# Making the identity on GpSimd and sending the second convolution's weights dense

## The chip, the cores and the metric

One Trainium2 chip, all 8 cores. Each core works on 4 of the 32 images and on nothing else; nothing is passed between cores. The metric is the device time in microseconds of the slowest core. A profile shows one execution on the slowest of its cores (here core 6), in microseconds from the start of its span.

## The reference

A ShuffleNet block on x of shape (32, 56, 56, 512), all in fp32:

```python
h = group_conv1x1(x, w1, b1)                      # 8 groups, 64 -> 16 channels each: 512 -> 128
h = relu(bn(h, bn1)); h = channel_shuffle(h, 8)
h = bn(depthwise3x3(h, dw_w, dw_b), bn2); h = bn(h, bn3)
h = bn(group_conv1x1(h, w2, b2), bn4)             # 8 groups, 16 -> 64 channels each: 128 -> 512
return relu(x + h)
```

## The kernel before

A core reads its 4 images once (25.7 MB) and writes them once (25.7 MB), channels on the partitions. The images are cut into 18 chunks of 7 or 14 rows (`CHUNKS`); a chunk is four slices of 128 channels, a 14-row chunk 1568 KB. x_sb has room for 14 chunks of 14 rows: chunks 0 to 14 have places of their own, chunks 15 to 17 take the places of chunks 0, 1 and 2 once these are stored. The result of a chunk is written over its x and stored from there.

For a chunk, TensorE does the first convolution into a pair of PSUM banks (`conv1`, L472), ScalarE writes relu of it, with the first batch norm, into r_sb (`relu_r`, L325). For a group of one or two chunks, ScalarE or VectorE multiplies by the centre tap and adds a column `beta` (`centre`, L335 and L411), then VectorE adds the other eight taps (L427) into s_sb. For each slice of 128 channels ScalarE puts x plus a column `bias4` into a pair of PSUM banks (`seed`, L345), TensorE adds the second convolution (`conv2`, L482), and ScalarE writes the relu over x (`relu_x`, L355). `TURNS` is the order written out by hand in which TensorE and ScalarE go through this: conv1 of chunks 0, 1 and 2, then ("w2", 0), then conv1 of chunk 3, then the four slices of chunk 0, and so on; seeds are made two turns ahead.

The turn ("w2", 0) makes the weights of the second convolution. They hold the fourth batch norm's scale, which the kernel works out itself, so they are the product of two 128x128 matrices for each slice: the weights laid out wide with zeros, and a diagonal matrix with the scales (`scale_w2`, L462, four matrix products, each two instructions in the trace); ScalarE copies the product to w2_sb (`copy_w2`, L321) and that copy sets w2_ready.

Two transfers bring constants. `consts` (128 x 171 columns, 85.5 KB, L264) holds w1 and 43 columns of parameters. `outer` (128 x 640 columns, 320 KB, L268) holds a 128x128 identity and the second weights already spread wide. `outer` and the diagonal lie in x_sb at the place of chunk 14, which is loaded only when w2_ready is set (L271).

All transfers are on SyncE's queue, in this order: consts, chunks 0, 1, 2, outer, chunks 3 to 13, a wait for w2_ready, chunk 14, the stores of chunks 0 to 3 (each waits for `out_ready` from ScalarE, L261), the loads of chunks 15 to 17 (each waits until the chunk that it displaces is stored, L256), the stores of chunks 4 to 17, and at the end a wait for every store (L279). Chunks from 9 on are stored in halves, the last one in quarters of 196 KB.

GpSimd (L282 to L314) fills a row of zeros (L294), waits for consts, makes two small differences (L296, L297), waits for VectorE's `taps_ready`, makes `beta` in five small steps (L301 to L305) and `scale4` (L308), waits for outer (L309), multiplies the identity by each of the four scale columns (L311), and makes `bias4` (L313, L314). VectorE makes the other scales (L387 to L408) from consts.

Of the kernel before, what the change touches and what calls it, by code (L numbers as in the profile page):

```python
# [7 lines left out]
ALU = mybir.AluOpType  # L8
# [3 lines left out]
P = 128  # L12
IMAGES, H, W, C = 32, 56, 56, 512
CORE_IMAGES = IMAGES // CORES
GROUPS = 8
B = C // 4
KC = C // P
CIN, MID = C // GROUPS, B // GROUPS
# [27 lines left out]
PAIRS = 4  # L46
# [16 lines left out]
O_B, O_G4, O_B4, O_M4 = (V4 + KC * k for k in range(1, 5))  # L63
N_PAR = V4 + KC * 5
N_VAR = 3 + KC
CONST_COLUMNS = KC * 2 * MID + N_PAR


def pixels(c):

    return (CHUNKS[c][2] - CHUNKS[c][1]) * W
# [21 lines left out]
def displaced(c):  # L93

    lo, hi = PLACE[c], PLACE[c] + KC * pixels(c)
    return [b for b in range(RESIDENT) if PLACE[b] < hi and lo < PLACE[b] + KC * pixels(b)] if c >= RESIDENT else []
# [6 lines left out]
def group_of(c):  # L103
    return next(g for g in range(N_GROUPS) if c in chunks_of(g))
# [44 lines left out]
def store_parts(c):  # L149

    if c == N_CHUNKS - 1:
        return [(k, k + 1) for k in range(KC)]
    return [(0, KC)] if c < N_CHUNKS // 2 else [(0, KC // 2), (KC // 2, KC)]


def build(nc, x, consts, outer, out):
    ctx = ExitStack()
    with ctx:
        def sb(name, shape, dtype=FP32):
            return ctx.enter_context(nc.sbuf_tensor(name, shape, dtype))  # L160

        def sem(name):
            return ctx.enter_context(nc.semaphore(name))
# [3 lines left out]
        s_sb = sb("s_sb", [P, S_RING, max(map(len, map(chunks_of, range(N_GROUPS)))) * MAX_N])  # L167
        const_sb = sb("const_sb", [P, CONST_COLUMNS])
        w1_sb = const_sb[:, 0:KC * 2 * MID].rearrange("p (k m) -> p k m", k=KC)
        par = const_sb[:, KC * 2 * MID:CONST_COLUMNS]  # L170
        only_early = x_sb[:, PLACE[RESIDENT - 1]:PLACE[RESIDENT - 1] + KC * pixels(RESIDENT - 1)]
        outer_sb = only_early[:, 0:P + C]
        ident = outer_sb[:, 0:P]
        w2_sb = sb("w2_sb", [P, C])
        diagonal = only_early[:, P + C:P + 2 * C].rearrange("p (k n) -> p k n", k=KC)
        zeros = s_sb[0:1, S_RING - 1, 0:C // 2].bitcast(BF16)
# [8 lines left out]
        ps = ctx.enter_context(nc.psum_tensor("ps", [P, 8, C], FP32))  # L185

        loaded = [sem(f"loaded{c}") for c in range(N_CHUNKS)]
        stored = [sem(f"stored{c}") for c in range(N_CHUNKS)]
        consts_in, outer_in = sem("consts_in"), sem("outer_in")
        filled = sem("filled")  # L190
        sqrt_in, sqrt_done = sem("sqrt_in"), sem("sqrt_done")
        prep, prep4 = sem("prep"), sem("prep4")
        bn1_ready = sem("bn1_ready")
# [17 lines left out]
        def dram(buf, c, lo=0, hi=KC):  # L211

            whole = buf[first_pixel(c) * C:(first_pixel(c) + pixels(c)) * C].rearrange("(p f) -> p f", p=P)
            return whole[:, lo * pixels(c):hi * pixels(c)]

        def on_chip(c, lo=0, hi=KC):
            return x_sb[:, PLACE[c] + lo * pixels(c):PLACE[c] + hi * pixels(c)]
# [4 lines left out]
        def bank(t, h):  # L222

            return ps[:, 2 * (t % PAIRS) + h, 0:HALF]
# [27 lines left out]
        @block.sync  # L252
        def _(sp):
            def load(c):
                for b in displaced(c):
                    sp.wait_ge(stored[b], 16 * len(store_parts(b)))  # L256
                sp.dma_start(on_chip(c), dram(x, c)).then_inc(loaded[c], 16)  # L257

            def store(c):
                for lo, hi in store_parts(c):  # L260
                    sp.wait_ge(out_ready, c * KC + hi)  # L261
                    sp.dma_start(dram(out, c, lo, hi), on_chip(c, lo, hi)).then_inc(stored[c], 16)

            sp.dma_start(const_sb[:, :], consts).then_inc(consts_in, 16)  # L264
            load(0)
            load(1)
            load(2)
            sp.dma_start(outer_sb[:, :], outer).then_inc(outer_in, 16)  # L268
            for c in range(3, RESIDENT - 1):
                load(c)  # L270
            sp.wait_ge(w2_ready, 1)  # L271
            load(RESIDENT - 1)
            for c in range(N_CHUNKS):
                store(c)
                if c == STORES_FIRST - 1:
                    for late in range(RESIDENT, N_CHUNKS):
                        load(late)
            for c in range(N_CHUNKS):
                sp.wait_ge(stored[c], 16 * len(store_parts(c)))  # L279

        @block.gpsimd
        def _(pool):  # L282
            count = [0]

            def then(ins, steps=1):

                count[0] += steps
                ins.then_inc(prep4, 1)
                pool.wait_ge(prep4, count[0])

            def col(c):
                return par[:, c:c + 1]

            pool.memset(zeros[:, :], 0.0).then_inc(filled, 1)  # L294
            pool.wait_ge(consts_in, 16)
            nc.gpsimd.tensor_tensor(dw_centred, col(DW_B), col(M2), ALU.subtract).then_inc(prep4, 1)  # L296
            then(nc.gpsimd.tensor_tensor(centred4, par[:, O_B:O_B + KC], par[:, O_M4:O_M4 + KC], ALU.subtract), 2)  # L297


            pool.wait_ge(taps_ready, 1)  # L300
            then(nc.gpsimd.tensor_tensor(after_bn2, dw_centred, scale2, ALU.mult))  # L301
            then(nc.gpsimd.tensor_tensor(after_bn2, after_bn2, col(B2), ALU.add))
            then(nc.gpsimd.tensor_tensor(after_bn2, after_bn2, col(M3), ALU.subtract))
            then(nc.gpsimd.tensor_tensor(after_bn2, after_bn2, scale3, ALU.mult))
            nc.gpsimd.tensor_tensor(beta, after_bn2, col(B3), ALU.add).then_inc(beta_ready, 1)  # L305


            then(nc.gpsimd.tensor_tensor(scale4, par[:, O_G4:O_G4 + KC], inv4, ALU.mult))  # L308
            pool.wait_ge(outer_in, 16)  # L309
            for k in range(KC):  # L310
                nc.gpsimd.tensor_scalar(diagonal[:, k], ident, scale4[:, k:k + 1], None, ALU.mult)\  # L311
                    .then_inc(diagonal_ready, 1)
            then(nc.gpsimd.tensor_tensor(centred4, centred4, scale4, ALU.mult))  # L313
            nc.gpsimd.tensor_tensor(bias4, centred4, par[:, O_B4:O_B4 + KC], ALU.add).then_inc(bias4_ready, 1)  # L314
# [145 lines left out]
        @block.tensor  # L460
        def _(pe):
            def scale_w2(t):  # L462

                pe.wait_ge(outer_in, 16)
                wait_for_pair(pe, t)
                for k in range(KC):
                    pe.wait_ge(diagonal_ready, k + 1)
                    last = nc.tensor.matmul(ps[:, 2 * (t % PAIRS), k * P:(k + 1) * P], outer_sb[:, P + k * P:P + (k + 1) * P],  # L468
                                            diagonal[:, k], start=(k == 0), stop=True, skip_group_check=True)
                last.then_inc(w2_scaled, 1)  # L470

            def conv1(t, c):  # L472
                pe.wait_ge(loaded[c], 16)
                wait_for_pair(pe, t)
                for h in range(pixels(c) // HALF):
                    for k in range(KC):
                        at = PLACE[c] + k * pixels(c) + h * HALF
                        last = nc.tensor.matmul(bank(t, h)[2 * MID * k:2 * MID * (k + 1)], w1_sb[:, k],  # L478
                                                x_sb[:, at:at + HALF], start=True, stop=True)
                last.then_inc(c1_done, 1)  # L480

            def conv2(t, u):  # L482
                c, k = u // KC, u % KC
                if u == 0:
                    pe.wait_ge(w2_ready, 1)
                if k == 0:
                    pe.wait_ge(tapped_late, N_LATE * (group_of(c) + 1))
                pe.wait_ge(seeded, u + 1)
                for h in range(pixels(c) // HALF):
                    last = nc.tensor.matmul(bank(t, h), w2_sb[:, k * P:(k + 1) * P], s_of(c, h * HALF, (h + 1) * HALF),  # L490
                                            start=False, stop=True, skip_group_check=True)
                last.then_inc(c2_done, 1)


            pe.wait_ge(filled, 1)
            for b in range(2 * PAIRS):
                nc.tensor.matmul(ps[:, b], zeros[0:1, 0:P], zeros[:, :], start=True, stop=True).then_inc(banks_open, 1)  # L497
            pe.wait_ge(consts_in, 16)
            for t, (kind, n) in enumerate(TURNS):
                if kind == "r":  # L500
                    conv1(t, n)
                elif kind == "x":
                    conv2(t, n)
                else:
                    scale_w2(t)
# [56 lines left out]
```

## Time and profile before

| | us |
|---|---|
| median of 3 runs | 161.59 (161.42 to 161.76) |
| the profiled execution, its own time | 161.21 |
| its span, slowest core (core 6) | 159.4 |
| spans of the 8 cores | 157.5 to 159.4 |
| busy: PE 129.3, DVE 126.1, ACT 126.7, POOL 6.8 | |

PE is TensorE's matrix products, PEld its weight loads, DVE is VectorE, ACT ScalarE, POOL GpSimd, and SPq SyncE as the issuer of transfers. The granted TensorE clock was 0.95 to 0.97 of full in the mean over the cores. Busy times are totals over stages that differ, so the views by stretch and by wait say more than the shares.

### The profile page before, as it was taken

To read this page: it belongs to the slowest core of one execution; us is meant where nothing else is said; L and a number is where in the kernel's file an instruction comes from. 1 tells how busy PE (TensorE), PEld (TensorE's weight loads), DVE (VectorE), ACT (ScalarE), POOL (GpSimd) and SP (SyncE) were. 2 spreads that over 40 slices of the span, in tenths; PEclk is the share of its full clock that TensorE was granted. 3 is DMA by queue.
4 is the path that set the end of the run, shared out by engine and by line. 5 is a ranking of instruction groups with operands and counts; after the bars stand their busy time and mean duration, and the time that the engine had idled before them with its cause. 6 is when DMAs were issued, how large, how long until landed. Compare 5 with 4: busy or idle time off the path is not lost.

```text
span 159.4 us, 1628 instructions; the slowest of 8 cores (157.5 to 159.4 us)
## 1 busy us (share of the span) xinstructions
PE 129.3 (81%) x528; PEld 54.8 (34%) x528; DVE 126.1 (79%) x136; ACT 126.7 (80%) x172; POOL 6.8 (4%) x19
## 2 busy tenths in 40 slices
PE   6271888979989798699999959999999999988000
PEld 2010223324435242354543525535434344422000
DVE  1419689999799999999999999999999999800000
ACT  3033359989999999569999998999999999999000
POOL 2200740000000000000000000000000000000000
PEclk9999978999999999779999999999999999999955
DMA  4899999999999999999999989999999999999992
GB/s 68 264 323 326 335 321 343 353 325 345 349 339 349 337 350 349 327 334 425 371 217 220 347 241 384 411 359 356 343 351 320 355 351 351 357 356 356 356 355 100
DMA packets 7063, 51.89 MB, mean 326 GB/s; under 512 B 784, under 2 KB 1424, under 8 KB 4368
## 3 DMA queue, kind: packets, MB, share of 16 engines
q1 hardware_dynamic: 7056, 51.80, 96.5%
q8 instruction: 4, 0.07, 0.3%
q14 instruction: 3, 0.02, 0.1%
HBM read 26.11 MB, written 25.69 MB: 325 GB/s over the span
## 4 chain that ended last, share of the span: by engine, by line
ACT 27%; DVE 27%; issue 15%; DMA 11%; PE 10%; SPq 2%; ACTq 0%; DVEq 0%
DVE s_sb L427 26%; ACT ps L352 14%; DMA x_sb<-x 11%; ACT x_sb L358 9%; PE ps L490 6%; PE ps L478 4%; ACT r_sb L332 2%; ACT s_sb L342 1%; DVE s_sb L415 1%; SPq L268 1%; SPq L257 1%; SPq L264 0%; ACTq L351 0%; DVEq L434 0%
## 5 line engine op out<-in xcount | busy, mean ns | idle before, releaser
L427 DVE SCALAR_TENSOR_TENSOR s_sb<-r_sb,const_sb,s_sb 128x770 f32<-128x770 f32 (+11 forms) x112 | 118.9, 1121 | 9.2 <-ACT s_sb L342 6.4
L490 PE MATMUL ps<-s_sb,w_sb 128*128 128x392 f32 x256 | 97.0, 520 | 7.7 <-DVE s_sb L427 4.0
L352 ACT ACTIVATE ps<-x_sb,work_sb 128x784 f32<-128x784 f32 (+1 forms) x72 | 65.8, 915 | 1.2 <-POOL work_sb L314 1.2
L490 PEld LDWEIGHTS ps<-s_sb,w_sb 128*128 128x128 f32 x256 | 45.6, 193 | 60.1 <-ACT ps L352 21.0
L358 ACT ACTIVATE x_sb<-ps 128x784 f32<-128x784 f32 (+1 forms) x72 | 57.2, 815 | 3.8 <-PE ps L490 3.8
L478 PE MATMUL ps<-x_sb,const_sb 128*32 128x392 f32 x256 | 28.5, 562 | 7.7 <-DMA x_sb<-x 7.7
L332 ACT ACTIVATE r_sb<-ps,work_sb 128x784 f32<-128x784 f32 (+1 forms) x18 | 17.4, 965 | 13.4 <-PE ps L478 13.4
L478 PEld LDWEIGHTS ps<-x_sb,const_sb 128*32 128x32 f32 x256 | 6.9, 116 | 25.6 <-issue 18.1
L342 ACT ACTIVATE s_sb<-r_sb,work_sb,const_sb 128x784 f32<-128x784 f32 (+2 forms) x7 | 8.0, 1137 | 0.2
L415 DVE TENSOR_SCALAR s_sb<-r_sb,const_sb,work_sb 128x784 f32<-128x784 f32 (+2 forms) x7 | 5.2, 740 | 0.0
L497 PE MATMUL ps<-s_sb 1*128 1x512 bf16 x8 | 3.6, 626 | 1.3 <-POOL s_sb L294 1.3
L311 POOL TENSOR_SCALAR x_sb<-x_sb,work_sb 128x128 f32<-128x128 f32 x4 | 3.7, 934 | 9.0 <-DMA x_sb<-outer 9.0
L388 DVE TENSOR_SCALAR sq_in<-const_sb 128x7 f32<-128x7 f32 x1 | 0.2, 171 | 3.1 <-DMA const_sb<-consts 3.1
L468 PE MATMUL ps<-x_sb 128*128 128x128 f32 x8 | 1.9, 322 | 0.9 <-POOL x_sb L311 0.8
L468 PEld LDWEIGHTS ps<-x_sb 128*128 128x128 f32 x8 | 1.2, 188 | 2.8 <-issue 1.7
L497 PEld LDWEIGHTS ps<-s_sb 1*128 1x128 bf16 x8 | 1.0, 136 | 3.0 <-issue 1.7
L319 ACT ACT_TABLE_LOAD x1 | 1.3, 1283 | 0.7 <-PEq L548 0.7
L319 ACT ACTIVATE sq_out<-sq_in 128x7 f32<-128x7 f32 x1 | 0.2, 208 | 1.3 <-DVE sq_in L388 1.3
L314 POOL TENSOR_TENSOR work_sb<-work_sb,const_sb 128x4 f32<-128x4 f32 x1 | 0.8, 816 | 0.1
L323 ACT COPY w_sb<-ps 128x512 f32<-128x512 f32 x1 | 0.6, 577 | 0.0
L294 POOL MEMSET s_sb<- 1x512 bf16 x1 | 0.5, 515 | 0.3 <-POOLq L548 0.3
L398 DVE TENSOR_SCALAR newton<-newton 128x7 f32<-128x7 f32 x2 | 0.3, 170 | 0.1
(24 smaller groups left out, 4.6 us busy)
## 6 DMA issues: line engine op xcount, KB each, us to landing
x_sb<-x SPq DMA_DIRECT2D x14, 1568.0 KB, 36.2
out<-x_sb SPq DMA_DIRECT2D x16, 784.0 KB, 21.3
out<-x_sb SPq DMA_DIRECT2D x7, 1568.0 KB, 27.7
x_sb<-x SPq DMA_DIRECT2D x4, 784.0 KB, 11.3
out<-x_sb SPq DMA_DIRECT2D x2, 392.0 KB, 12.2
out<-x_sb SPq DMA_DIRECT2D x4, 196.0 KB, 10.2
x_sb<-outer SPq DMA_DIRECT2D x1, 320.0 KB, 14.2
const_sb<-consts SPq DMA_DIRECT2D x1, 85.5 KB, 2.4
```

The costliest lines, as they stand in the source:

```text
L257: sp.dma_start(on_chip(c), dram(x, c)).then_inc(loaded[c], 16)
L311: nc.gpsimd.tensor_scalar(diagonal[:, k], ident, scale4[:, k:k + 1], None, ALU.mult)\
L332: nc.scalar.activation(by_bank(r_rows(image, lo, hi)), pair(t), ACT.Relu, bias=bias1, scale=scale1).then_inc(r_ready, 1)
L342: nc.scalar.activation(s_of_group(g), r_rows(*group_rows(g)), ACT.Identity, bias=beta, scale=tap_column(0, 0)).then_inc(centred_act, 1)
L352: nc.scalar.activation(pair(t), by_bank(on_chip(c, k, k + 1)), ACT.Identity, bias=bias4[:, k:k + 1]).then_inc(seeded, 1)
L358: nc.scalar.activation(by_bank(on_chip(c, k, k + 1)), pair(t), ACT.Relu).then_inc(out_ready, 1)
L415: nc.vector.tensor_scalar(s_of_group(g), r_rows(*group_rows(g)), tap_column(0, 0), beta, ALU.mult, ALU.add).then_inc(centred_dve, 1)
L427: nc.vector.scalar_tensor_tensor(dst, rows(r_rows(image, lo + dr, hi + dr), dc), tap_column(dr, dc), dst, ALU.mult, ALU.add).then_inc(done, 1)
L468: last = nc.tensor.matmul(ps[:, 2 * (t % PAIRS), k * P:(k + 1) * P], outer_sb[:, P + k * P:P + (k + 1) * P], diagonal[:, k], start=(k == 0 ...
L478: last = nc.tensor.matmul(bank(t, h)[2 * MID * k:2 * MID * (k + 1)], w1_sb[:, k], x_sb[:, at:at + HALF], start=True, stop=True)
L490: last = nc.tensor.matmul(bank(t, h), w2_sb[:, k * P:(k + 1) * P], s_of(c, h * HALF, (h + 1) * HALF), start=False, stop=True, skip_group_c ...
L497: nc.tensor.matmul(ps[:, b], zeros[0:1, 0:P], zeros[:, :], start=True, stop=True).then_inc(banks_open, 1)
```

## The change

The transfer `outer` is gone. GpSimd makes the identity with a memset and an affine_select, zeroes the space of the wide weights, and later copies the weights from a dense form to their places in eight copies of 64 partitions x 16 elements. The dense form comes as 64 more columns of `consts` (128 x 235 columns now, 117.5 KB). A new semaphore `tables` counts these steps; TensorE's scale_w2 waits for it. The scratch space given to GpSimd's own transfers, of which the kernel has none, is halved.

```diff
--- before.py
+++ after.py
@@ -63,7 +63,8 @@
 O_B, O_G4, O_B4, O_M4 = (V4 + KC * k for k in range(1, 5))
 N_PAR = V4 + KC * 5
 N_VAR = 3 + KC
-CONST_COLUMNS = KC * 2 * MID + N_PAR
+W2_AT = KC * 2 * MID + N_PAR
+CONST_COLUMNS = W2_AT + KC * MID
 
 
 def pixels(c):
@@ -153,7 +154,7 @@
     return [(0, KC)] if c < N_CHUNKS // 2 else [(0, KC // 2), (KC // 2, KC)]
 
 
-def build(nc, x, consts, outer, out):
+def build(nc, x, consts, out):
     ctx = ExitStack()
     with ctx:
         def sb(name, shape, dtype=FP32):
@@ -167,10 +168,11 @@
         s_sb = sb("s_sb", [P, S_RING, max(map(len, map(chunks_of, range(N_GROUPS)))) * MAX_N])
         const_sb = sb("const_sb", [P, CONST_COLUMNS])
         w1_sb = const_sb[:, 0:KC * 2 * MID].rearrange("p (k m) -> p k m", k=KC)
-        par = const_sb[:, KC * 2 * MID:CONST_COLUMNS]
+        par = const_sb[:, KC * 2 * MID:W2_AT]
+        w2_dense = const_sb[:, W2_AT:CONST_COLUMNS].rearrange("p (k b g) -> p k g b", k=KC, b=2)
         only_early = x_sb[:, PLACE[RESIDENT - 1]:PLACE[RESIDENT - 1] + KC * pixels(RESIDENT - 1)]
-        outer_sb = only_early[:, 0:P + C]
-        ident = outer_sb[:, 0:P]
+        ident = only_early[:, 0:P]
+        w2_wide = only_early[:, P:P + C]
         w2_sb = sb("w2_sb", [P, C])
         diagonal = only_early[:, P + C:P + 2 * C].rearrange("p (k n) -> p k n", k=KC)
         zeros = s_sb[0:1, S_RING - 1, 0:C // 2].bitcast(BF16)
@@ -186,8 +188,9 @@
 
         loaded = [sem(f"loaded{c}") for c in range(N_CHUNKS)]
         stored = [sem(f"stored{c}") for c in range(N_CHUNKS)]
-        consts_in, outer_in = sem("consts_in"), sem("outer_in")
+        consts_in = sem("consts_in")
         filled = sem("filled")
+        tables = sem("tables")
         sqrt_in, sqrt_done = sem("sqrt_in"), sem("sqrt_done")
         prep, prep4 = sem("prep"), sem("prep4")
         bn1_ready = sem("bn1_ready")
@@ -265,7 +268,6 @@
             load(0)
             load(1)
             load(2)
-            sp.dma_start(outer_sb[:, :], outer).then_inc(outer_in, 16)
             for c in range(3, RESIDENT - 1):
                 load(c)
             sp.wait_ge(w2_ready, 1)
@@ -292,6 +294,12 @@
                 return par[:, c:c + 1]
 
             pool.memset(zeros[:, :], 0.0).then_inc(filled, 1)
+            pool.memset(ident, 1.0).then_inc(tables, 1)
+            pool.memset(w2_wide, 0.0).then_inc(tables, 1)
+            pool.wait_ge(tables, 2)
+            nc.gpsimd.affine_select(ident, ident, pattern=[[-1, P]], base=0, channel_multiplier=1,
+                                    compare_op=ALU.is_equal, fill=0.0).then_inc(tables, 1)
+            pool.wait_ge(tables, 3)
             pool.wait_ge(consts_in, 16)
             nc.gpsimd.tensor_tensor(dw_centred, col(DW_B), col(M2), ALU.subtract).then_inc(prep4, 1)
             then(nc.gpsimd.tensor_tensor(centred4, par[:, O_B:O_B + KC], par[:, O_M4:O_M4 + KC], ALU.subtract), 2)
@@ -306,7 +314,12 @@
 
 
             then(nc.gpsimd.tensor_tensor(scale4, par[:, O_G4:O_G4 + KC], inv4, ALU.mult))
-            pool.wait_ge(outer_in, 16)
+            for n, (e, k) in enumerate((e, k) for e in range(2) for k in range(KC)):
+                half = slice(e * CIN, (e + 1) * CIN)
+                at = 2 * (2 * k + e)
+                dst = w2_wide[half, k * P:(k + 1) * P].rearrange("p (g j) -> p g j", g=GROUPS)
+                nc.gpsimd.tensor_copy(dst[:, :, at:at + 2], w2_dense[half, k]).then_inc(tables, 1)
+                pool.wait_ge(tables, 4 + n)
             for k in range(KC):
                 nc.gpsimd.tensor_scalar(diagonal[:, k], ident, scale4[:, k:k + 1], None, ALU.mult)\
                     .then_inc(diagonal_ready, 1)
@@ -461,11 +474,11 @@
         def _(pe):
             def scale_w2(t):
 
-                pe.wait_ge(outer_in, 16)
+                pe.wait_ge(tables, 3 + 2 * KC)
                 wait_for_pair(pe, t)
                 for k in range(KC):
                     pe.wait_ge(diagonal_ready, k + 1)
-                    last = nc.tensor.matmul(ps[:, 2 * (t % PAIRS), k * P:(k + 1) * P], outer_sb[:, P + k * P:P + (k + 1) * P],
+                    last = nc.tensor.matmul(ps[:, 2 * (t % PAIRS), k * P:(k + 1) * P], w2_wide[:, k * P:(k + 1) * P],
                                             diagonal[:, k], start=(k == 0), stop=True, skip_group_check=True)
                 last.then_inc(w2_scaled, 1)
 
@@ -530,12 +543,8 @@
     for e in range(2):
         w1[e * CIN:(e + 1) * CIN, :, e * MID:(e + 1) * MID] = np.asarray(L0_conv_w1)[e::2].transpose(1, 0, 2)
 
-    w2 = np.zeros((P, KC, P), np.float32)
-    for j in range(MID):
-        w2.reshape(P, C)[j::MID, CIN * (j // 2):CIN * (j // 2 + 1)] = \
-            np.asarray(L0_conv_w2)[j // 2, GROUPS * (j % 2):GROUPS * (j % 2 + 1)]
-    consts = np.ascontiguousarray(np.concatenate([w1.reshape(P, -1), params], axis=1))
-    outer = np.ascontiguousarray(np.concatenate([np.eye(P, dtype=np.float32), w2.transpose(2, 1, 0).reshape(P, C)], axis=1))
+    w2 = np.asarray(L0_conv_w2).reshape(KC, 2, MID, CIN).transpose(1, 3, 0, 2).reshape(P, KC * MID)
+    consts = np.ascontiguousarray(np.concatenate([w1.reshape(P, -1), params, w2], axis=1))
 
 
     x_cores = np.asarray(x).reshape(CORES, CORE_IMAGES * H * W, KC, P)
@@ -543,11 +552,11 @@
     for core in range(CORES):
         chunks = [x_cores[core, first_pixel(c):first_pixel(c) + pixels(c)].transpose(2, 1, 0).reshape(-1)
                   for c in range(N_CHUNKS)]
-        in_maps.append({"x": np.concatenate(chunks), "consts": consts, "outer": outer})
-
-    nc = bacc.Bacc("TRN2", target_bir_lowering=False, dynamic_dma_scratch_size=256)
+        in_maps.append({"x": np.concatenate(chunks), "consts": consts})
+
+    nc = bacc.Bacc("TRN2", target_bir_lowering=False, dynamic_dma_scratch_size=128)
     args = [nc.dram_tensor(name, in_maps[0][name].shape, FP32, kind="ExternalInput").ap()
-            for name in ("x", "consts", "outer")]
+            for name in ("x", "consts")]
     out = nc.dram_tensor("out", (CORE_IMAGES * H * W * C,), FP32, kind="ExternalOutput").ap()
     build(nc, *args, out)
     result = run_bass_kernel_spmd(nc, in_maps, core_ids=list(range(CORES)))
```

## Rows read from the trace of the kernel before

**Rows 1.** The page: DMA share in 40 slices of the span, HBM traffic.

```profile
DMA  4899999999999999999999989999999999999992
...
HBM read 26.11 MB, written 25.69 MB: 325 GB/s over the span
```

**Rows 2.** Busy times by stretch; the last three columns: clock, DMA share, GB/s.

```profile
30.00:72.00 42.00, 37.46 (x184) 16.09 (x183) 40.82 (x32) 38.42 (x49) 0.00 (x0) 0.96 1.00 342
80.00:88.00 8.00, 8.00 (x45) 3.58 (x34) 7.86 (x6) 8.00 (x11) 0.00 (x0) 1.00 0.99 218
92.00:96.00 4.00, 2.09 (x6) 0.92 (x6) 4.00 (x3) 4.00 (x6) 0.00 (x0) 1.00 0.92 243
96.00:147.00 51.00, 50.20 (x159) 22.16 (x157) 42.15 (x50) 50.27 (x73) 0.00 (x0) 1.00 1.01 358
147.00:154.00 7.00, 0.00 (x0) 0.00 (x0) 0.00 (x0) 0.41 (x1) 0.00 (x0) 0.81 1.01 365
```

**Rows 3.** The chain of waits, last piece: start, length, what.

```profile
146.91 0.50 ACT x_sb L358
```

**Rows 4.** DMA issues: out<-in, count, size of each, us from issue to landing.

```profile
out<-x_sb SPq DMA_DIRECT2D x4, 196.0 KB, 10.2
x_sb<-outer SPq DMA_DIRECT2D x1, 320.0 KB, 14.2
const_sb<-consts SPq DMA_DIRECT2D x1, 85.5 KB, 2.4
```

**Rows 5.** What SyncE's queue waited for: us in total, times, longest.

```profile
SPq L262 <- ACT x_sb L358: 81.8, 26, 11.7
SPq L256 <- DMA out<-x_sb: 22.7, 1, 22.7
SPq L257 <- DMA out<-x_sb: 6.1, 1, 6.1
```

**Rows 6.** Timeline, 0 to 24 us: start, length, engine, line [idle before <- releaser].

```profile
0.73 0.52 POOL L294 MEMSET s_sb<- 1x512 bf16 x1 [0.29 <-POOLq L548]
...
1.16 1.37 SPq L257 DMA_DIRECT2D x_sb<-x  x3
...
2.57 1.38 SPq L268 DMA_DIRECT2D x_sb<-outer  x1
...
3.17 0.19 POOL L296 TENSOR_TENSOR work_sb<-const_sb 128x1 f32<-128x1 f32 x1 [1.93 <-DMA const_sb<-consts]
...
4.00 19.57 SPq L257 DMA_DIRECT2D x_sb<-x  x12
...
6.46 0.19 POOL L301 TENSOR_TENSOR work_sb<-work_sb 128x1 f32<-128x1 f32 x1 [2.94 <-DVE const_sb L408]
...
7.68 0.20 POOL L308 TENSOR_TENSOR work_sb<-const_sb,sq_out 128x4 f32<-128x4 f32 x1
...
10.43 0.71 ACT L342 ACTIVATE s_sb<-r_sb,work_sb,const_sb 128x392 f32<-128x392 f32 x1
11.27 6.80 DVE L427 SCALAR_TENSOR_TENSOR s_sb<-r_sb,const_sb,s_sb 128x385 f32<-128x385 f32 x12 [4.96 <-ACT s_sb L342]
...
15.49 2.84 PE L478 MATMUL ps<-x_sb,const_sb 128*32 128x392 f32 x16 [3.69 <-DMA x_sb<-x]
...
16.91 3.68 POOL L311 TENSOR_SCALAR x_sb<-x_sb,work_sb 128x128 f32<-128x128 f32 x4 [9.03 <-DMA x_sb<-outer]
...
18.70 1.56 PE L468 MATMUL ps<-x_sb 128*128 128x128 f32 x6 [0.37 <-POOL x_sb L311]
...
19.51 0.62 DVE L427 SCALAR_TENSOR_TENSOR s_sb<-r_sb,const_sb,s_sb 128x385 f32<-128x385 f32 x1 [1.43 <-ACT r_sb L332]
...
20.84 0.82 POOL L314 TENSOR_TENSOR work_sb<-work_sb,const_sb 128x4 f32<-128x4 f32 x1
...
22.22 0.58 ACT L323 COPY w_sb<-ps 128x512 f32<-128x512 f32 x1
```

**Rows 7.** GpSimd's line L311 alone: duration in ns min/median/max.

```profile
L311 POOL TENSOR_SCALAR x_sb<-x_sb,work_sb x4: 597/750/1641, 16.9 to 19.7; 128x128 f32<-128x128 f32 x4
```

## The prediction

> **What bounds the kernel now.** I read the DMA line of the page first. From the second of its forty slices to the thirty-ninth the 16 DMA engines are busy for 8 or 9 tenths and more [rows 1]. The view by stretch says the same with more figures: a share of 1.00 or 1.01 at 342 to 365 GB/s in the long stretches, and still so from 147 to 154 us, when no compute engine does anything any more [rows 2]. The chain of waits ends with ScalarE's last relu at 146.91 + 0.50 = 147.41 us [rows 3]; the span ends at 159.4. What fills the 12 us between is the queue: the last four stores, 196 KB each, land a median 10.2 us after their issue, while a transfer of 85.5 KB into an idle queue at the start takes 2.4 us [rows 4]. So some 10.2 − 2.4 = 7.8 us of older work stands ahead of the last stores. The end is set by the bytes that the DMA engines still owe, and the engines behind the chain's 147 us have about 8 us of slack. SyncE waits 81.8 us in all for ScalarE before its stores [rows 5], which looks like a compute bound, but these waits drain nothing as long as older transfers are queued behind it.
>
> Twice the queue moves much less although it counts as busy: 218 GB/s from 80 to 88 us and 243 GB/s from 92 to 96 [rows 2]. It is the part in which SyncE has waited for stores 0 and 1 to land (22.7 us) and then for store 2 (6.1 us) [rows 5], so that little stands in the queue. Why the packets then take longer the trace does not say.
>
> **The change part by part.** *The transfer outer goes:* 320 KB = 327,680 bytes. At the 342 GB/s of 30 to 72 us that is 0.96 us of queue, at the 365 of the end 0.90 [rows 2]. Another reading is by landing: chunk 2 lets TensorE start at 15.49, outer lets GpSimd start at 16.91, 1.42 us later [rows 6]. I take the rate, 0.96, because what counts at the end is the sum of bytes, and keep 1.42 as the upper end.
>
> *Its issue goes:* SyncE spends 1.38 us on it and then 19.57 us on the twelve loads behind it [rows 6]. Those issues come some 1.4 us earlier, but SyncE is already held up by the full queue: its first three loads took 1.37 us to issue, and twelve at that pace would take 5.5, not 19.57. Worth nothing by itself; every load, however, starts 0.96 us sooner because outer is no longer ahead of it.
>
> *consts grows* by 32,768 bytes ahead of everything. At 342 GB/s that is 0.10 us. Nothing shows what a longer row costs at the start, so the bounds are: nothing below, as more bytes cannot land sooner than fewer; above, the whole 2.4 us scaled by size, 2.4 × 32/85.5 = 0.90 us [rows 4]. I take 0.10: most of 2.4 us cannot be bytes, as 85.5 KB at 342 GB/s are 0.26 us.
>
> *GpSimd's new start* lies ahead of its wait for consts. L294 ends at 0.73 + 0.52 = 1.25 us, and GpSimd then idles 1.93 us until 3.17 [rows 6]. The identity's memset (128 elements a partition), the wide memset (512) and the affine_select (128) follow. Nearest rows: L294 writes 512 elements of one partition in 0.52 us, and L311 passes 128x128 in 0.60 to 1.64 us [rows 6, 7]. I take 0.2 + 0.6 + 1.0 and two waits, in all 2 us, ending at about 3.3. The upper bound prices every 128 columns as the slowest L311: 6 × 1.64 = 9.8, ending at 11.1. Queued behind it are L296 and L297, then beta's steps, which took from 6.46 to 7.68 [rows 6]. Nothing needs beta before ScalarE's first centre at 10.43 [rows 6], 2.7 us after it was ready. At the estimate nothing is late. At the bound beta comes at 11.1 + 0.4 + 1.2 = 12.7, the first taps 2.3 us late; VectorE has 1.43 us of idle time before 19.51 [rows 6], so 0.9 us would remain on the compute chain, against 8 us of slack.
>
> An affine_select may need code of its own on GpSimd. The Trainium skill's GPSIMD Engine Reference (section Instruction dispatch) says that the first call to a freshly loaded kernel pays an instruction load of about 6 us which no profile row shows; by an estimate from it the tables would stand 6 us later and the sum would stay as it is, as this is less than the bound from rows.
>
> *The eight spreading copies* replace the wait for outer. Each has 16 elements a partition and is followed by a wait; the small steps at L301 to L305 run at (7.68 − 6.46)/5 = 0.24 us each, their waits included, and the slowest small step, L314, takes 0.82 [rows 6]. So 2 us, at most 7. They start at about 7.9 instead of idling to 16.91, and end near 10. The four products for the diagonal took 3.68 us [rows 6], beside a VectorE that was partly busy; they start now under VectorE's taps (11.27 to 18.07), where one took 1.64 and not 0.60 [rows 6, 7], so I allow 4 × 0.6 to 4 × 1.64 = 2.4 to 6.6 us. bias4 follows by about 15 instead of 21.66, at the worst by 7.9 + 7 + 6.6 + 1.1 = 22.6.
>
> *TensorE and ScalarE:* scale_w2 no longer waits for the diagonal. Its matrices come behind conv1 of chunk 2, which ends at 15.49 + 2.84 = 18.33; before they began at 18.70 and followed GpSimd's pace [rows 6]. w2's copy, at 22.22 before, moves to about 21 [rows 6]; ScalarE's first seed, which needs bias4, can come sooner as well. Chunk 14's load and the first stores are released by that, but the queue is full then, so nothing of it reaches the end. The compute chain gains up to a microsecond early and is bound by VectorE later; with 8 us of slack I count nothing either way.
>
> **The sum.** −0.96 + 0.10 = −0.86 us, all of it in the queue. The bounds: −1.42 + 0.10 = −1.3 and −0.96 + 0.90 = −0.06. The profiled execution's time is 161.21 (span 159.4 and 1.8 around it): 160.35 after the change. The median of the runs shown is 161.59, 0.38 above that execution; from the median the same step gives **160.7**. A measurement of this kernel can tell 0.2%, 0.32 us, from no change; 0.86 us is 0.5%.
>
> **The rivals.** *Absorbed, 161.6.* The end may hang on something that does not move with the bytes: SyncE's long waits for ScalarE [rows 5], or a DMA engine that lags behind the other fifteen for reasons of its own. For it: the chain of waits names ScalarE, not the queue. Against it: the queue's share of 1.01 for 7 us after ScalarE has ended [rows 2]. Half absorbed would still be 161.2. Chance 0.17.
>
> *Slower, 162.3.* The place is the slow stretch from 80 to 96 us. The rate falls where stores 2 and 3 stand nearly alone in the queue, on grounds that I can't see, so a shift of loads against stores can lengthen it. A microsecond more at 218 instead of 358 GB/s costs 1 − 218/358 = 0.39 us [rows 2]; the gain of 0.86 is gone from 2.2 us of lengthening on, and at 4 us the time is 161.6 − 0.86 + 1.56 = 162.3. Against it: bytes and order are the same there, and all cores shift alike. Chance 0.10.
>
> *A whole transfer's fixed cost goes too, 159.8.* What the rows allow at most is 1.42 us between two landings, plus the 0.4 us or so that an earlier start of the compute chain may hand to the slow stretch by filling the queue sooner: 161.6 − 1.3 − 0.4 = 159.8. Chance 0.05. The Trainium skill's DMA: Bandwidth & Descriptors (section Anatomy of one DMA) fits a transfer with 2.0 us fixed plus its bytes at 436 GB/s; by an estimate from that fit the lost transfer alone would be worth 2.75 us and the time be 158.9. The trace speaks against it: outer landed 1.42 us after its predecessor, so its fixed part ran beside other packets.
>
> *The change does not do what it says:* only if the dense consts cost 0.90 us at the start and delay every load by it, the bound above. That gives 161.5; it is counted with the absorbed case.
>
> **How the numbers follow.** The forecast has 0.68: from 160.1 to 161.2, the bounds −1.3 to −0.4 with the spread of the runs. Absorbed 0.17, slower 0.10, fixed cost 0.05. The range of 8 in 10 holds the forecast's own and the absorbed case: 160.1 to 161.6. Faster by over 0.2%: 0.68 and 0.05, less a little at the forecast's edge, 0.72; within 0.2% the absorbed case and that edge, 0.18; slower 0.10.
>
> **What would show it.** Right: HBM reads of 25.81 MB instead of 26.11; chunk 3's conv1 about 0.9 us sooner; w2's copy at about 21; a DMA share of 1 up to 153 and the last store landing about 0.9 us sooner, with ScalarE's end within a microsecond of 147.4. Wrong: a DMA queue that runs dry before the end, VectorE's first taps later than 13 us, a slow stretch at 80 us that is longer by over 2 us, or an end that stays at 159.4 while the reads have shrunk.

## The result and the profile after

Over 11 runs of each kernel the median went from 161.74 to 160.95 us. The ratio taken over all these runs is 0.9935, 95% interval [0.9912, 0.9958]: 0.65% or 1.05 us faster, between 0.68 and 1.42; the two medians by themselves differ by 0.79. The forecast was 0.86 us (0.53%) and 160.7.

The page of the changed kernel, on its slowest core (core 5):

```profile
span 159.6 us, 1639 instructions; the slowest of 8 cores (157.0 to 159.6 us)
...
DMA  5999999999999999999999989999999999999992
...
HBM read 25.81 MB, written 25.69 MB: 323 GB/s over the span
```

The reads are smaller by the 0.30 MB that were counted, and the DMA line is as full as before [rows 1]. The span is not shorter than the 159.4 of before: this profiled execution took 161.34 us, the longest of the 11 (160.27 to 161.34), and before's 161.21 was shorter than any of the 11 there (161.39 to 163.02). One execution of each cannot show 1 us at the end; the runs do, and the profile has to be read for the steps.

Timeline of the changed kernel, core 5, 0 to 24 us, against [rows 6]:

```profile
0.80 0.38 SPq L267 DMA_DIRECT2D const_sb<-consts  x1
1.23 25.57 SPq L260 DMA_DIRECT2D x_sb<-x  x15
1.25 0.19 POOL L297 MEMSET x_sb<- 128x128 f32 x1
...
1.40 0.52 POOL L298 MEMSET x_sb<- 128x512 f32 x1
...
1.99 0.29 POOL L300 TENSOR_SCALAR_AFFINE_SELECT x_sb<-x_sb 128x128 f32<-128x128 f32 x1
...
3.92 0.19 POOL L304 TENSOR_TENSOR work_sb<-const_sb 128x1 f32<-128x1 f32 x1 [1.64 <-DMA const_sb<-consts]
...
8.61 1.99 POOL L321 COPY x_sb<-const_sb 64x16 f32<-64x16 f32 x8
...
10.69 2.60 POOL L324 TENSOR_SCALAR x_sb<-x_sb,work_sb 128x128 f32<-128x128 f32 x4
10.71 0.72 ACT L355 ACTIVATE s_sb<-r_sb,work_sb,const_sb 128x392 f32<-128x392 f32 x1
...
13.57 0.52 POOL L327 TENSOR_TENSOR work_sb<-work_sb,const_sb 128x4 f32<-128x4 f32 x1
...
16.33 2.84 PE L491 MATMUL ps<-x_sb,const_sb 128*32 128x392 f32 x16 [3.86 <-DMA x_sb<-x]
...
19.11 2.08 PE L481 MATMUL ps<-x_sb 128*128 128x128 f32 x8
...
21.28 2.03 PE L491 MATMUL ps<-x_sb,const_sb 128*32 128x392 f32 x16
...
21.75 0.57 ACT L336 COPY w_sb<-ps 128x512 f32<-128x512 f32 x1
```

GpSimd's new start is over at 2.28, and GpSimd still waits 1.64 us for consts: nothing was delayed. bias4 is there at 14.09 (21.66 before), and scale_w2 follows conv1 of chunk 2 (16.33 + 2.84 = 19.17) instead of GpSimd. The two profiles show different cores, on which the first product of chunk 3 starts at nearly the same time (21.31 before, 21.28 after), so the shift of the queue is best taken over all: 21.34 us before and 20.57 after, means over the eight cores, 0.77 us sooner.

The end of the changed kernel: the last piece of its chain of waits, two stretches, and the DMA issues.

```profile
146.74 0.50 ACT x_sb L371
```

```profile
96.00:147.00 51.00, 50.03 (x158) 22.00 (x157) 41.99 (x50) 50.09 (x72) 0.00 (x0) 1.00 1.01 359
147.00:154.00 7.00, 0.00 (x0) 0.00 (x0) 0.00 (x0) 0.24 (x1) 0.00 (x0) 0.62 1.01 351
```

```profile
out<-x_sb SPq DMA_DIRECT2D x4, 196.0 KB, 10.1
const_sb<-consts SPq DMA_DIRECT2D x1, 117.5 KB, 3.0
```

ScalarE ends at 147.24 (147.41 in [rows 3]), the queue works on for 7 us at a share of 1.01, and the last stores land a median 10.1 us after their issue, as in [rows 2, 4].

### The profile page after: what moved, and what is told of

The parts are those of the page before. It is cut to its first block, busy times and chain, and to the rows that moved or that the text cites. A ratio compares the mean times of both kernels' runs of the same rounds, so it can differ in the third digit from the quotient of the medians.

```text
span 159.6 us, 1639 instructions; the slowest of 8 cores (157.0 to 159.6 us)
## 1 busy us (share of the span) xinstructions
PE 126.4 (79%) x528; PEld 54.4 (34%) x528; DVE 126.0 (79%) x136; ACT 126.8 (79%) x172; POOL 7.9 (5%) x30
## 4 chain that ended last, share of the span: by engine, by line
DVE 38%; ACT 23%; issue 15%; DMA 9%; PE 6%; SPq 1%; DVEq 0%; ACTq 0%
DVE s_sb L440 36%; ACT ps L365 13%; DMA x_sb<-x 9%; ACT x_sb L371 8%; PE ps L503 4%; PE ps L491 2%; ACT r_sb L345 2%; DVE s_sb L428 1%; ACT s_sb L355 1%; SPq L260 1%; SPq L267 0%; DVEq L447 0%; ACTq L364 0%
## 5 line engine op out<-in xcount | busy, mean ns | idle before, releaser
L503 PE MATMUL ps<-s_sb,w_sb 128*128 128x392 f32 x256 | 94.5, 510 | 10.5 <-DVE s_sb L440 6.2
L503 PEld LDWEIGHTS ps<-s_sb,w_sb 128*128 128x128 f32 x256 | 44.8, 189 | 60.8 <-ACT ps L365 20.1
L491 PE MATMUL ps<-x_sb,const_sb 128*32 128x392 f32 x256 | 28.0, 553 | 8.4 <-DMA x_sb<-x 8.3
L324 POOL TENSOR_SCALAR x_sb<-x_sb,work_sb 128x128 f32<-128x128 f32 x4 | 2.6, 666 | 0.1
L481 PEld LDWEIGHTS ps<-x_sb 128*128 128x128 f32 x8 | 1.8, 328 | 1.3 <-issue 1.3
L321 POOL COPY x_sb<-const_sb 64x16 f32<-64x16 f32 x8 | 1.6, 194 | 0.5
## 6 DMA issues: line engine op xcount, KB each, us to landing
out<-x_sb SPq DMA_DIRECT2D x4, 196.0 KB, 10.1
const_sb<-consts SPq DMA_DIRECT2D x1, 117.5 KB, 3.0
```

Of the source, the lines that this page charges most:

```text
L321: nc.gpsimd.tensor_copy(dst[:, :, at:at + 2], w2_dense[half, k]).then_inc(tables, 1)
```

## The experiments

The theory: the end is the sum of the bytes in the queue. The first rival: what helped is that the tables, and with them the compute chain, came sooner. The second: a transfer has a fixed cost whatever its size. All ratios are to the kernel before on the same chip. The diffs are excerpts, and what stands behind a # in them is a note. The changed kernel was measured again:

> The changed kernel as it is, on the same chip as the next run and with the same runs of the kernel before: 0.9935 again if the change's gain does not hang on one chip.

Measured: 0.9936 [0.9913, 0.9959].

**The bytes back, without their use.** `spare` is an input of zeros that no instruction reads; chunk 14's load, whose place it shares, waits for it too.

```diff
             load(2)
+            sp.dma_start(spare_sb[:, :], spare).then_inc(spare_in, 16)   # 320 KB, or 960 KB
...
             sp.wait_ge(w2_ready, 1)
+            sp.wait_ge(spare_in, 16)
```

> The changed kernel with a 320 KB transfer that nobody uses back at the old place of the tables' transfer; GpSimd still makes the tables. Queue theory (the end is the sum of bytes): 0.96 us are lost again, ratio to the kernel before 0.9935 + 0.0059 = 0.9994. Table theory (the gain came from earlier tables and an earlier compute chain): the ratio stays at 0.9935.

Measured: 0.9996 [0.9977, 1.0015]. The gain is gone although GpSimd makes the tables early. That decides against the tables' timing. The chunks behind the unused bytes came late again too (chunk 3's first product at 21.55 us, mean over the cores), so whether the rest of the compute chain counts is decided only by the delays further down.

> As the run with 320 KB back, but the unused transfer has 960 KB. Queue theory: 983,040 bytes at 342 GB/s are 2.87 us more than the changed kernel, ratio 0.9935 + 0.0178 = 1.0113. Fixed-cost theory (a transfer costs about the same whatever its size): no more than with 320 KB, about 1.000. Table theory: 0.9935.

Measured: 1.0118 [1.0089, 1.0147]. From 0.9935, 320 KB cost 0.0061 and 960 KB 0.0183, three times as much: 0.99 and 2.96 us, 332 GB/s. No fixed cost is left over. That the three comes out so exactly is luck: the intervals, of 0.002 to 0.003 each way, would also allow a fixed cost of some 0.6 us (an estimate from the three of them), but not one of 2. The Trainium skill's DMA: Bandwidth & Descriptors (section Anatomy of one DMA — SWDGE (gpsimd) path) fits 2.0 us of fixed cost to a transfer that GpSimd issues. Here SyncE issues the transfers, into a full queue, and no such cost appears in the time.

**The bytes at the head**, ahead of chunk 0:

```diff
+            sp.dma_start(spare_sb[:, :], spare).then_inc(spare_in, 16)
             load(0)
```

> The same unused 320 KB ahead of chunk 0, so that all compute starts some 0.9 us later as well. Queue theory: the place does not matter, 0.9994 as with the bytes at the old place. If the compute chain's start counts: another 0.9 us on top, 1.005.

Measured: 1.0017 [0.9998, 1.0035]. Chunk 0's first product did start 1.1 us later (8.80 us against 7.69, means over the cores). The ratio lies above the 0.9996 of the old place, but the intervals overlap; the 1.005 of a compute chain that counts in full is excluded.

**The compute chain late**, by idle work on GpSimd ahead of beta:

```diff
+            for n in range(5):                                          # or 12
+                pool.memset(only_early[:, P + 2 * C:], 0.0).then_inc(delayed, 1)
+                pool.wait_ge(delayed, n + 1)
             pool.wait_ge(taps_ready, 1)
```

> The changed kernel, with five memsets of 128x1984 (about 2.0 us each by the 0.52 us of 128x512) on GpSimd ahead of beta. beta comes at about 15.6 instead of 8.4, ScalarE's first centre 4.9 us late, VectorE some 3 us late behind its 2.0 us of idle time. Queue theory: the compute chain has about 8 us of slack, so the ratio stays at 0.9935. Compute theory (the chain of waits ends with ScalarE): 3 us more, 1.012.

Measured: 0.9941 [0.9916, 0.9966], no change. Timeline of core 7, then the end of its chain of waits:

```profile
3.44 8.98 POOL L310 MEMSET x_sb<- 128x1984 f32 x5
...
13.85 0.71 ACT L359 ACTIVATE s_sb<-r_sb,work_sb,const_sb 128x392 f32<-128x392 f32 x1 [4.30 <-POOL work_sb L317]
```

```profile
149.44 0.50 ACT x_sb L375
```

The first centre waits 4.30 us for GpSimd, ScalarE ends at 149.94 instead of 147.24, and the time stays.

> Twelve of the memsets ahead of beta instead of five, by the last run 1.8 us each: beta stands at 3.4 + 21.6 + 1.4 = 26.4 us, ScalarE's first centre at 26.4 instead of 13.85. Five moved ScalarE's end to 149.9 and left the time alone; seven more are 12.6 us more of delay, ScalarE's end at about 162 and the last store two to three microseconds later. Queue theory with some 8 us of slack: the queue now runs dry before the end and the time rises to about 166 to 168, ratio 1.03. If the time stayed at 0.994, compute would not matter at all and the theory's slack would be wrong.

Measured: 1.0351 [1.0336, 1.0366], 167.46 us. End of the chain and two stretches on core 0:

```profile
162.69 0.50 ACT x_sb L375
```

```profile
96.00:147.00 51.00, 49.03 (x171) 23.45 (x169) 50.27 (x48) 49.41 (x64) 0.00 (x0) 0.97 0.83 316
147.00:154.00 7.00, 6.94 (x19) 3.01 (x18) 6.34 (x12) 7.00 (x11) 0.00 (x0) 1.00 0.56 229
```

Now the queue does run dry: shares of 0.83 and 0.56 instead of 1.01. ScalarE ends 163.19 − 147.24 = 16.0 us later, and the time grows by 167.46 − 160.95 = 6.5. The difference, 9.4 us, is the slack that the queue gave. Means over the eight cores of the same two profiles give 8.3: ScalarE ends 14.8 us later and the spans grow by 6.5.

**A wider consts alone**, on the kernel before:

```diff
-CONST_COLUMNS = KC * 2 * MID + N_PAR
+PAR_END = KC * 2 * MID + N_PAR
+CONST_COLUMNS = PAR_END + KC * MID          # 64 columns of zeros
```

> The kernel before, with 64 unused columns of zeros in consts (117.5 KB instead of 85.5) and everything else as it was. Queue theory: 32,768 bytes at 342 GB/s, 0.10 us, ratio 1.0006. If longer rows at the head delay every load by the upper bound: 0.90 us, ratio 1.0056.

Measured: 1.0011 [0.9991, 1.0031]. The 0.10 us can't be told from nothing, but the upper bound of 0.90 us (1.0056) is excluded. This run also has the halved scratch space of the change, so the two together show no effect beyond the interval.

**The slow stretch.** The loads of chunks 15 to 17 come behind six stores, or five:

```diff
-STORES_FIRST = 4
+STORES_FIRST = 6          # or 5
```

> The changed kernel with the loads of chunks 15 to 17 issued behind six stores instead of four, so that the queue holds 3.1 MB more between 78 and 88 us. If the slow stretch (218 GB/s at a full DMA share) comes from a queue that holds little: it fills up, up to 4.4 us are gained, ratio down to 0.966. If its rate is set elsewhere: no gain, 0.9935. If chunk 15's load, which TensorE takes at 106 us, now comes late: slower than 0.9935.

> The same with five stores ahead of the loads of chunks 15 to 17: 1.6 MB more in the queue. Thin-queue theory: half of the gain, ratio about 0.98. Rate set elsewhere: 0.9935.

Measured: 0.9951 [0.9924, 0.9977] with six and 0.9928 [0.9915, 0.9941] with five, neither apart from 0.9935. By stretch, the changed kernel (core 5) first, then six stores (core 4):

```profile
80.00:88.00 8.00, 8.00 (x36) 4.04 (x37) 7.86 (x6) 7.84 (x10) 0.00 (x0) 1.00 1.00 213
88.00:92.00 4.00, 4.00 (x14) 2.22 (x12) 4.00 (x4) 4.00 (x6) 0.00 (x0) 1.00 0.99 358
92.00:96.00 4.00, 1.32 (x5) 0.65 (x4) 4.00 (x3) 3.31 (x5) 0.00 (x0) 1.00 0.90 254
```

```profile
80.00:88.00 8.00, 8.00 (x36) 3.98 (x36) 7.86 (x6) 7.83 (x11) 0.00 (x0) 1.00 1.03 349
88.00:92.00 4.00, 4.00 (x13) 2.09 (x11) 4.00 (x3) 4.00 (x7) 0.00 (x0) 1.00 1.06 226
92.00:96.00 4.00, 1.31 (x5) 0.71 (x5) 4.00 (x3) 3.10 (x4) 0.00 (x0) 1.00 0.96 216
```

With two more stores in the queue the stretch is not filled; it comes 8 us later. By then the three loads have been issued and stand behind the stores (core 4, six stores):

```profile
77.73 5.24 SPq L260 DMA_DIRECT2D x_sb<-x  x3
```

They are issued by 82.97 us, and the slow stretch begins at 88. So a queue that holds little is not its cause. The trace's packet records say what it goes with. A store of 14 rows is 128 packets of 12.25 KB, which take about 570 ns each; on the profiled cores the mean is 970 in store 3 of the changed kernel, 945 in store 4 with five ahead and 931 in store 5 with six (840 to 972 over all cores of the three profiles). It is each time the last store before the loads. The first such store behind the loads takes 469 to 470.

That suggests a price for going from stores to loads. One read more among stores only, near the end:

```diff
+                if c == 12:
+                    sp.wait_ge(stored[3], 16)
+                    sp.dma_start(x_sb[:, PLACE[3]:PLACE[3] + 640], spare).then_inc(spare_in, 16)
```

> The changed kernel with the unused 320 KB read between the stores of chunk 12 and chunk 13, near the end of the queue, where nothing but stores is left. Queue theory by bytes alone: the place does not matter, 0.96 us, ratio 0.9994. Switch theory (what is slow in the queue is the last store before loads, about 900 ns a packet instead of 570): another change from stores to a load costs extra, up to 2.8 us by 8 packets an engine at 350 ns more, ratio about 1.005 to 1.017.

Measured: 1.0033 [1.0012, 1.0054]. That is above the 0.9994 forecast for the bytes alone and below most of the 1.005 to 1.017 that was worked out from the packets. The rate around that read, core 4, and the same stretches of the changed kernel, core 5:

```profile
120.00:128.00 8.00, 8.00 (x34) 3.32 (x34) 7.86 (x11) 8.00 (x11) 0.00 (x0) 1.00 1.01 345
128.00:136.00 8.00, 7.94 (x23) 3.59 (x22) 7.83 (x14) 8.00 (x12) 0.00 (x0) 1.00 1.02 311
136.00:144.00 8.00, 7.44 (x20) 2.92 (x19) 1.97 (x4) 8.00 (x15) 0.00 (x0) 1.00 1.02 368
```

```profile
128.00:136.00 8.00, 7.94 (x22) 3.39 (x20) 7.86 (x14) 8.00 (x12) 0.00 (x0) 1.00 1.02 356
136.00:144.00 8.00, 7.44 (x20) 2.88 (x19) 2.68 (x5) 8.00 (x17) 0.00 (x0) 1.00 1.02 353
```

It falls to 311 GB/s and then rises to 368, where the changed kernel has 356 and 353. So the rate does drop around such a read, and part of that comes back. Whether the time pays more than for the same bytes at the old place is not shown: that run's interval, 0.9977 to 1.0015, overlaps this one. The price of a switch, if it has one, stays open.

**The late loads beside the stores**, on ScalarE's queue, at two slices of chunk 8 and the first of chunk 9:

```diff
-                if c == STORES_FIRST - 1:
-                    for late in range(RESIDENT, N_CHUNKS):
-                        load(late)
...
+                if kind == "x" and n in (32, 34, 36):
+                    c = RESIDENT + (n - 32) // 2
+                    for b in displaced(c):
+                        act.wait_ge(stored[b], 16 * len(store_parts(b)))
+                    nc.scalar.dma_start(on_chip(c), dram(x, c)).then_inc(loaded[c], 16)
```

> The changed kernel with the loads of chunks 15 to 17 issued from ScalarE's queue, at the slices of chunk 8, so that they run beside stores instead of between them. Switch theory: no store stands last before the loads, the slow 2 to 3 us go, ratio down to about 0.98; if reads and writes beside each other cost as much as a switch: 0.9935 or slower. If chunk 15 comes late for TensorE at 106 us: slower.

Measured: 0.9902 [0.9866, 0.9938]. Once more with more rounds:

> The run with the loads of chunks 15 to 17 on ScalarE's queue once more, with more rounds. If its 0.9902 is real: 0.990, some 0.5 us below the changed kernel in this call. If it was spread: 0.9935, the same as the changed kernel.

Measured: 0.9891 [0.9867, 0.9914], 160.16 us, beside 0.9936 [0.9913, 0.9959] for the changed kernel on the same chip. It is the fastest version here: twice below the changed kernel, by 0.3 and 0.45%, with intervals that just touch the second time. Its profile (core 0) does not bear out the reason it was tried for:

```profile
80.00:88.00 8.00, 8.00 (x36) 3.89 (x36) 7.86 (x6) 8.00 (x11) 0.00 (x0) 1.00 1.03 339
88.00:92.00 4.00, 4.00 (x13) 2.07 (x12) 4.00 (x3) 4.00 (x6) 0.00 (x0) 1.00 1.05 224
92.00:96.00 4.00, 2.08 (x6) 0.98 (x5) 4.00 (x3) 3.52 (x5) 0.00 (x0) 0.90 0.97 282
```

The slow stretch is still there. The rates show where the half microsecond is gained: from 72 to 120 us the cores move 342 GB/s in the mean against 338 in the changed kernel on the same chip, and from 120 to 147 us about 351 in both. Four GB/s over 48 us are 0.2 MB, or 0.6 us. Why more is moved around the late loads stays open.

## Why the prediction came out

*What bounds the kernel:* held, and shown. Unused bytes put the time back (0.9996) and three times as many cost three times as much, while 2.7 us of later compute cost nothing. The slack of "about 8 us" measured 9.4 on the profiled cores, 8.3 in the mean of all.

*The transfer's size:* held. 0.96 us was forecast for the 320 KB; the runs give 0.99, with some 0.5 either way, so the close agreement is luck. The whole change measured 1.05 (0.68 to 1.42) against 0.86, which lies inside.

*consts:* the 0.10 us is too small to be seen; its upper bound fell, and with it the case that the change undoes itself. consts itself does land later, 2.7 us after its issue instead of 2.2 in the mean over the cores, a delay that the 0.10 does not count; but chunk 0's first product starts no later for it (7.69 us, 7.86 before).

*GpSimd's start* was sized too large: 2 us forecast, 2.28 − 1.25 = 1.0 measured, since the affine_select took 0.29 us and not 1.0. The Trainium skill's GPSIMD Engine Reference (section Instruction dispatch) has about 6 us for the first call to a freshly loaded kernel; here the affine_select starts at 1.99, right behind the memset's end at 1.92, so no such load appears. The spreading copies took 1.99 us (2 forecast), the diagonal 2.60 (2.4 to 6.6), and bias4 came at 14.1 (about 15).

*w2's copy* "at about 21" is 21.75 on this core, 20.8 in the mean over all. The chunks came sooner, 0.77 us where 0.9 was counted, and since 2.7 us of delay cost nothing, none of it reached the end by way of compute.

*The slow stretch* is the step that failed. The prediction put its low rate on a queue in which "little stands"; with more in the queue it stayed as slow and moved with the last store before the loads. Nor was store 2 slow, which the prediction had standing "nearly alone" with store 3: 557 ns a packet against 970 in the changed kernel. The rival built on it, a longer stretch, did not occur.

*What would show it* was partly ill chosen. "An end that stays at 159.4 while the reads have shrunk" was to speak against the forecast, and the profiled execution shows 159.6. Executions of one kernel spread by 1 us here, as much as the effect, so a single one could not serve for that.

The times of all three rivals (161.6, 162.3, 159.8) lie outside the interval of the result, 160.3 to 161.1. The absorbed case fell also with the 0.9996 and the 1.0118, a fixed cost of 2 us with their ratio of three.

## What to carry to other kernels

Where the DMA queue is full from the start to beyond the last instruction, price a change by its bytes over the queue's own rate, and price the compute that it moves at nothing up to the queue's slack; both can be tested with a transfer nobody uses and a delay nobody needs. A chain of waits that ends with a compute engine can hide this: look at what the queue still does after that engine has stopped. For an effect as small as the spread of the runs, let the profile show the steps and leave the end to the runs.

## What the runs showed of the hardware

The last store ahead of loads ran at 840 to 972 ns a packet instead of about 570, the first one behind them at 470, with the DMA engines counted as busy throughout. What makes it slow is not shown.

A memset on GpSimd holds up some of VectorE's instructions. With the five memsets running from 3.44 to 12.42 us (core 7), VectorE shows

```profile
3.79 0.17 DVE L414 TENSOR_TENSOR newton<-newton,sq_in 128x7 f32<-128x7 f32 x1
4.00 1.22 DVE L415 TENSOR_SCALAR newton<-newton 128x7 f32<-128x7 f32 x1
...
5.84 1.18 DVE L415 TENSOR_SCALAR newton<-newton 128x7 f32<-128x7 f32 x1
```

The tensor_scalar takes 1.2 us, and 0.17 in the changed kernel, where the memsets are over by then; the tensor_tensor keeps its 0.17. Both end within 0.03 us of the end of the memset that runs beside them (5.19 and 7.00 us), as if they were held until it is over. Longer tables made in this place could thus hold up VectorE's scales as well, not only beta; no run tried it.
